# Head pairs' features as two 64-row products, three feature banks, and a shared projection bank

### What is the reference?

```python
def _L0_attn_ref(x, Wq, bq, Wk, bk, Wv, bv, Wproj, bproj, wq_feat, wk_feat):
    q = (x @ Wq + bq).reshape(b, n, H, DH)
    k = (x @ Wk + bk).reshape(b, n, H, DH)
    v = (x @ Wv + bv).reshape(b, n, H, DH)
    q_prime = jnp.exp(jnp.einsum('bnhd,df->bnhf', q, wq_feat))
    k_prime = jnp.exp(jnp.einsum('bnhd,df->bnhf', k, wk_feat))
    k_sum = k_prime.sum(axis=1)
    D_inv = 1.0 / (jnp.einsum('bnhf,bhf->bnh', q_prime, k_sum) + 1e-06)
    context = jnp.einsum('bnhf,bnhd->bhfd', k_prime, v)
    out = jnp.einsum('bnhf,bhfd,bnh->bnhd', q_prime, context, D_inv)
    return out.reshape(b, n, H * DH) @ Wproj + bproj
...
x = x + attn(layernorm(x))
x = x + ffn(layernorm(x))     # relu(y @ w1[e] + b1[e]) @ w2[e] + b2[e], e = argmax(mean(y) @ Wr + br)
```

### Which lines change?

A feature step handles a pair of heads at once: four products of 64 rows and 256 columns, the even head's from rows 0 to 63 and the odd head's from rows 64 to 127, in alternation, instead of products of 128 rows with zeros in half of them. Each head's 512 columns go to one bank of a ring of three; a bank belongs to a head and no longer to a token tile. The third bank comes from the projections: the streams b = 0 and 1 share one bank CY, in a new order of parts (PLAN_A) with a list of its own for VectorE (EVICT_A), and with waits on the other stream's eviction. The output projection uses CX[1] for all four of its results. The names PC become PX and PY, and one of the four banks of the feed-forward part is PF[2]. The remaining lines of the diff are renamings.

```diff
-    PF = ctx.enter_context(nc.psum_tensor("pf", [128, 1024], F32))
+    PF = [ctx.enter_context(nc.psum_tensor(f"pf{i}", [128, 512], F32)) for i in range(3)]
     PA = ctx.enter_context(nc.psum_tensor("pa", [128, 1024], F32))
-    PC = [ctx.enter_context(nc.psum_tensor(f"pc{i}", [128, 1024], F32)) for i in range(2)]
-    CX = [PC[i][:, 0:512] for i in range(2)]
-    CY = [PC[i][:, 512:1024] for i in range(2)]
-    bX = [PC[0][:, 0:512], PC[0][:, 512:1024]]
-    bY = [PC[1][:, 0:512], PC[1][:, 512:1024]]
+    PX = [ctx.enter_context(nc.psum_tensor(f"px{i}", [128, 512], F32)) for i in range(2)]
+    PY = ctx.enter_context(nc.psum_tensor("py", [128, 512], F32))
+    CX = [PX[i][:, :] for i in range(2)]
+    CY = PY[:, :]
+    bX = [PX[0][:, :], PX[1][:, :]]
+    bY = [PY[:, :], PF[2][:, :]]
...
-    PLAN_A = [[(0, 1)], [(1, 1)], [(0, 2)], [(1, 2)], [(0, 6)], [(1, 6)], [(0, 5)], [],
-              [(1, 5)], [(0, 7)], [(1, 7)], [(0, 4)], [(1, 4)], [(0, 3)], [(1, 3)], []]
+    PLAN_A = [[(0, 1)], [(1, 1)], [(0, 2)], [(0, 6)], [(1, 2)], [(1, 6)], [(0, 7)], [(0, 5)],
+              [(1, 7)], [(0, 3)], [(0, 4)], [(1, 5)], [(1, 4)], [], [(1, 3)], []]
+    EVICT_A = [[], [], [(0, 2)], [], [(1, 2)], [], [], [(0, 7)],
+               [], [(0, 3)], [(0, 4)], [(1, 7)], [(1, 4)], [], [(1, 3)], []]
...
-              (2, 0, 4), (2, 4, 6), None, (2, 6, 8), (3, 0, 4), (3, 4, 8), None, None]
+              (2, 0, 4), (2, 4, 8), None, None, (3, 0, 4), (3, 4, 8), None, None]
...
+    def evictions(T, k):
+        return EVICT_A[k] if T < 2 * NG else plan(T, k)
...
-            act.activation(qk[f % 4][:, h * 512:h * 512 + 512], PF[:, h * 512:h * 512 + 512],
+            act.activation(qk[f % 4][:, h * 512:h * 512 + 512], PF[hf % 3][:, :],
                            AF.Exp).then_inc(s_exp, 1)
...
-                bank, sn, done = CY[b], snap[b][0], s_c11[b]
+                bank, sn, done = CY, snap[b][0], s_c11[b]
...
-            dve.scalar_tensor_tensor(dst, (CX if half == 0 else CY)[1], 1.0, dst,
+            dve.scalar_tensor_tensor(dst, CX[1], 1.0, dst,
...
-                for b, n in plan(T, 2 * i) + plan(T, 2 * i + 1):
+                for b, n in evictions(T, 2 * i) + evictions(T, 2 * i + 1):
...
-                if proj and i in (0, 2, 5, 6):
-                    residual(u_p, {0: 0, 2: 1, 5: 2, 6: 3}[i])
+                if proj and i in (0, 2, 4, 6):
+                    residual(u_p, {0: 0, 2: 1, 4: 2, 6: 3}[i])
...
-        def feat_k(hf):
-            f, tt = hf // 2, hf % 2
+        def feat_k(f):
             g, p, half = f // 16, (f % 16) // 2, f % 2
-            if hf % 32 == 0:
+            if f % 16 == 0:
                 for b in range(2):
                     pe.wait_ge(s_c11[b], 2 * g + 1)
                     pe.wait_ge(s_c12[b], 2 * g + 1)
                     pe.wait_ge(s_c21[b], 2 * g + 1)
                     pe.wait_ge(s_c22[b], 2 * g + 1)
-            if hf >= 2:
-                pe.wait_ge(s_exp, hf - 1)
-            c = half * 256 + tt * 128
-            pe.matmul(PF[:, tt * 512:tt * 512 + 512], KT[g % 2][:, p, c:c + 128],
-                      wkf[:, :], start=True, stop=True).then_inc(s_ft, 1)
+            if f >= 1:
+                pe.wait_ge(s_exp, 2 * f - 1)
+            for tt in range(2):
+                for par in range(2):
+                    c = half * 256 + tt * 128
+                    r = slice(64 * par, 64 * par + 64)
+                    i_f = pe.matmul(PF[(2 * f + par) % 3][:, tt * 256:tt * 256 + 256],
+                                    KT[g % 2][r, p, c:c + 128],
+                                    wkf[r, par * 256:par * 256 + 256], start=True, stop=True,
+                                    skip_group_check=True)
+                    if tt == 1:
+                        i_f.then_inc(s_ft, 1)
...
-            for par in range(2):
+            for tt in range(2):
                 for c in range(2):
                     o = (P % 2) * 512 + (par * 2 + c) * 65
-                    w = tt * 512 + par * 256 + c * 128
+                    w = par * 512 + tt * 256 + c * 128
...
-        def feat_q(hf):
-            f, par = hf // 2, hf % 2
+        def feat_q(f):
             u, p = (f - FB) // 8, f % 8
             g = u // 2
-
-
-            if p % 2 == 0 and par == 0:
+            if p % 2 == 0:
                 if u % 2 == 0:
                     s_rdy = s_c11[0] if p < 4 else s_c21[0]
                 else:
@@ -1181,13 +1190,17 @@
                 pe.wait_ge(s_rdy, 2 * NG + 2 * g + (1 if p % 4 == 0 else 2))
             if f == FB:
                 pe.wait_ge(s_pconst, 32)
-            pe.wait_ge(s_exp, hf - 1)
+            pe.wait_ge(s_exp, 2 * f - 1)
+            t0 = (u % 2) * 256
             for c in range(2):
-                t0 = (u % 2) * 256
-                i_f = pe.matmul(PF[:, par * 512 + c * 256:par * 512 + c * 256 + 256],
-                                wqf[:, par * 256 + c * 128:par * 256 + c * 128 + 128],
-                                KT[g % 2][:, p, t0:t0 + 256], start=True, stop=True)
-            i_f.then_inc(s_ft, 1)
+                for par in range(2):
+                    r = slice(64 * par, 64 * par + 64)
+                    i_f = pe.matmul(PF[(2 * f + par) % 3][:, c * 256:c * 256 + 256],
+                                    wqf[r, par * 256 + c * 128:par * 256 + c * 128 + 128],
+                                    KT[g % 2][r, p, t0:t0 + 256], start=True, stop=True,
+                                    skip_group_check=True)
+                    if c == 1:
+                        i_f.then_inc(s_ft, 1)
...
             elif n == 2:
                 if T in (0, 1):
                     pe.wait_ge(s_wk[3] if T == 0 else s_wv[1], 16)
-                if T >= 1:
-                    pe.wait_ge(s_c12[b], T)
+                if b == 1:
+                    pe.wait_ge(s_c11[0], T + 1)
+                elif T > 2 * NG:
+                    pe.wait_ge(s_c12[0], T)
+                elif T >= 1:
+                    pe.wait_ge(s_c12[1], T)
...
             elif n == 5:
-                pe.wait_ge(s_c11[b], T + 1)
+                if b == 1:
+                    pe.wait_ge(s_c12[0], T + 1)
+                elif T < 2 * NG:
+                    pe.wait_ge(s_c11[1], T + 1)
+                else:
+                    pe.wait_ge(s_c11[0], T + 1)
...
-            if n < 2 and lo == 0:
+            if n == 0 and lo == 0:
                 pe.wait_ge(s_wp, 16)
                 pe.wait_ge(s_c21[1], 2 * NG)
-                pe.wait_ge(s_c12[1], 2 * NG)
             elif lo == 0:
-                pe.wait_ge(s_res, n - 1)
+                pe.wait_ge(s_res, n)
             for dc in range(lo, hi):
-                i_p = pe.matmul((CX if half == 0 else CY)[1],
+                i_p = pe.matmul(CX[1],
...
-                if 0 <= hf < 2 * FB:
-                    feat_k(hf)
-                elif 2 * FB <= hf < 4 * FB:
-                    feat_q(hf)
+                if k % 2 == 0 and 0 <= hf < 2 * FB:
+                    feat_k(hf // 2)
+                elif k % 2 == 0 and 2 * FB <= hf < 4 * FB:
+                    feat_q(hf // 2)
```

More of the change, by code:

```diff
@@ L739, in chain_kq @@
                 dve.wait_ge(s_sA[b], T + 1)
-                bank, sn, done = CY[b], snap[b][0], s_c11[b]
+                bank, sn, done = CY, snap[b][0], s_c11[b]
             elif n == 3:
                 dve.wait_ge(s_sB[b], T + 1)
-                bank, sn, done = CY[b], snap[b][1], s_c12[b]
+                bank, sn, done = CY, snap[b][1], s_c12[b]
             elif n == 7:
@@ L746, in chain_kq @@
                 dve.wait_ge(s_sC[b], T + 1)
-                bank, sn, done = CY[b], snap[b][2], s_c22[b]
+                bank, sn, done = CY, snap[b][2], s_c22[b]
             else:
@@ L779, in chain_v @@
             dve.scalar_tensor_tensor(V[T // 2 % 2][:, t, h:h + 8, 0:64],
-                                     CY[b].rearrange("p (h k) -> p h k", k=64), 1.0,
+                                     CY.rearrange("p (h k) -> p h k", k=64), 1.0,
                                      sn.rearrange("p (h k) -> p h k", k=64),
@@ L940, in dve_prog @@
         dve.wait_ge(s_rpe, 1)
-        c = mark(dve.tensor_copy(dsc[:, 64:72], PF[:, 0:8]))
+        c = mark(dve.tensor_copy(dsc[:, 64:72], PF[0][:, 0:8]))
         dve.wait_ge(s_d, c)
@@ L949, in dve_prog @@
         dve.wait_ge(s_rpe, 2)
-        c = mark(dve.scalar_tensor_tensor(dsc[:, 80:88], PC[0][:, 0:8], 1.0 / SEQ, brep[:, :],
+        c = mark(dve.scalar_tensor_tensor(dsc[:, 80:88], PX[0][:, 0:8], 1.0 / SEQ, brep[:, :],
                                           ALU.mult, ALU.add))
@@ L1139, in feat_k @@
                     pe.wait_ge(s_c22[b], 2 * g + 1)
-            if hf >= 2:
-                pe.wait_ge(s_exp, hf - 1)
-            c = half * 256 + tt * 128
-            pe.matmul(PF[:, tt * 512:tt * 512 + 512], KT[g % 2][:, p, c:c + 128],
-                      wkf[:, :], start=True, stop=True).then_inc(s_ft, 1)
+            if f >= 1:
[10 more added lines that the diff above has]
```

(17 more changed lines are left out.)

### What does the profiler show before the change?

How to read it: one execution, slowest core, us unless ns; L and a number is a source line. 1 busy time by engine, 2 the same in 40 slices (tenths; PEclk the granted TensorE clock), 3 DMA queues, 4 the chain that set the end, 5 groups by cost and what they waited for, 6 DMA issues and landing times.

```text
span 2954.8 us, 57477 instructions; the slowest of 8 cores (2823.3 to 2954.8 us)
## 1 busy us (share of the span) xinstructions
PE 2843.3 (96%) x18008; PEld 1556.2 (53%) x18338; DVE 1543.6 (52%) x3099; ACT 1215.4 (41%) x2117; POOL 558.5 (19%) x306
## 2 busy tenths in 40 slices
PE   4999999989999999699999999998999999999999
PEld 2666666667777777344444444443444444444443
DVE  5666666456666766656554555556333333333332
ACT  2777777777777777444444444442000000000000
POOL 1111111014444444410000000002111111111120
PEclk9999999999999999999999999999998888888888
DMA  9766555557888886965624443557554343434342
GB/s 204 200 141 147 150 137 123 119 141 196 218 214 217 219 222 197 215 142 137 143 86 118 118 115 93 130 135 200 177 172 157 128 157 128 158 127 159 126 162 80
DMA packets 349663, 458.63 MB, mean 155 GB/s; under 512 B 210352, under 2 KB 282304, under 8 KB 337088
## 3 DMA queue, kind: packets, MB, share of 16 engines
q1 hardware_dynamic: 327568, 395.41, 47.9%
q0 software_dynamic: 12592, 25.97, 6.2%
q10 hardware_dynamic: 9216, 33.56, 2.8%
HBM read 249.64 MB, written 180.36 MB: 146 GB/s over the span
## 4 chain that ended last, share of the span: by engine, by line
PE 94%; issue 2%; DVE 2%; DMA 2%; ACT 1%; SPq 0%; DVEq 0%; ACTq 0%; POOLq 0%
PE pc L1341 22%; PE pc L1270 13%; PE pc L1386 13%; PE pc L1396 13%; PE pc L1288 7%; PE pc L1262 7%; PE pa L1396 4%; PE pf L1187 4%; PE pa L1341 4%; PE pf L1143 3%; PE pa L1207 2%; PE pa L1163 2%; ACT arena L535 1%; DMA arena<-w,idxw 0%; DMA arena<-arena 0%
## 5 line engine op out<-in xcount | busy, mean ns | idle before, releaser
L535 ACT ACTIVATE arena<-pf 128x512 bf16<-128x512 f32 x1024 | 601.3, 595 | 261.0 <-PE pf L1187 148.2
L1341 PE MATMUL pc<-arena 128*128 128x512 bf16 x3010 | 682.1, 380 | 17.3 <-DMA arena<-w,idxh 12.7
L1341 PEld LDWEIGHTS pc<-arena 128*128 128x128 bf16 x3072 | 300.7, 98 | 378.2 <-issue 18.0
L1270 PE MATMUL pc<-arena 128*128 128x256 bf16 x3584 | 464.2, 273 | 36.9 <-DMA arena<-arena 33.5
L1090 DVE SCALAR_TENSOR_TENSOR arena<-pc,arena 128x512 f32<-128x512 f32 x192 | 132.8, 692 | 531.9 <-PE pc L1386 341.6
L1386 PE MATMUL pc<-arena 128*128 128x512 bf16 x1505 | 396.3, 424 | 8.8 <-DVE arena L1090 6.3
L1270 PEld LDWEIGHTS pc<-arena 128*128 128x128 bf16 x3584 | 349.7, 98 | 98.7 <-issue 35.0
L1396 PE MATMUL pc<-arena 128*128 128x512 bf16 x1506 | 394.2, 422 | 5.1 <-DMA arena<-w,idxw 2.3
L995 DVE SCALAR_TENSOR_TENSOR arena<-pc,arena 128x512 bf16<-128x512 f32 x256 | 176.8, 691 | 285.1 <-ACT arena L628 161.9
L1557 POOL TENSOR_TENSOR arena<-arena,ctxT 128x1024 f32<-128x1024 f32 x64 | 158.3, 2493 | 718.2 <-DMA arena<-x1scr 718.2
L1386 PEld LDWEIGHTS pc<-arena 128*128 128x128 bf16 x1536 | 163.3, 106 | 231.3 <-issue 187.0
(11 more groups left out here) (106 smaller groups left out, 2861.4 us busy)
## 6 DMA issues: line engine op xcount, KB each, us to landing
arena<-x SPq DMA_DIRECT2D x64, 1024.0 KB, 7.0
hscr<-arena SPq DMA_DIRECT2D x128, 512.0 KB, 3.3
arena<-hscr SPq DMA_DIRECT2D x64, 1024.0 KB, 6.7
x1scr<-arena SPq DMA_DIRECT2D x32, 1024.0 KB, 5.8
out<-arena ACTq DMA_DIRECT2D x64, 512.0 KB, 5.9
arena<-x1scr SPq DMA_DIRECT2D x31, 1024.0 KB, 10.5
xqscr<-arena SPq DMA_DIRECT2D x16, 1792.0 KB, 8.8
arena<-xqscr SPq DMA_DIRECT2D x16, 1792.0 KB, 12.1
```

What stands on the lines that cost most here:

```text
L535: act.activation(qk[f % 4][:, h * 512:h * 512 + 512], PF[:, h * 512:h * 512 + 512], AF.Exp).then_inc(s_exp, 1)
L1270: i_m = pe.matmul(bank[:, jj * 256:(jj + 1) * 256], wt[:, dc, c:c + 128], xt[:, dc, :], start=(first and dc == 0 and jj == 0), stop=(dc == ...
L1341: i_m = pe.matmul(bank, wt[:, dc, :], mv[:, dc, :], start=(first and dc == 0), stop=(dc == 3), skip_group_check=True)
```

### How fast was the old version?

| what | value |
|---|---|
| time, median of 3 runs | 2828.72 us (2827.34 to 2831.23) |
| profiled execution's own time and span | 2954.8 us, slowest core 0; the cores of the other die span 2823.3 to 2829.0 us |
| mean granted TensorE clock | 0.943 to 0.948 on cores 0 to 3, 0.992 to 0.994 on cores 4 to 7 |
| page, core 0, share of the span | PE 96%, PEld 53%, DVE 52%, ACT 41%, POOL 19% |
| core 5, 200 to 600 us (keys, values) | PE 400.00 us busy, DVE 238.20, ACT 295.23, clock 1.00 |
| core 5, 600 to 1200 us (mostly queries) | PE 590.06 us busy, DVE 403.61, ACT 433.20, clock 1.00 |
| core 5, 2200 to 2820 us (feed-forward) | PE 619.05 us busy, DVE 239.76, ACT 0, clock 1.00 |

### What happened to the run time?

Change in run time: +1.1%.

The changed kernel takes 2861.38 us (median; 2855.77 to 2862.35), against 2828.72 us before: ratio 1.011, 95% interval 1.0097 to 1.0123. It is slower by about 33 us.

A forecast was written before the change was run, and what follows sets the result against it. TensorE was taken to bound both stages the change touches, so its savings would show until ScalarE or the shared bank takes over. Sum: 2829 - 109 + 45 + 10 = 2775 us, range 2715 to 2860.

The forecast's parts named there:

- the changes of shape: TensorE, feature products: the array changes shape twice per pair, 1024 times, at an estimated 40 to 50 ns each, about 45 us back.
- the output projection: Output projection in one bank: two slots between its results, so it costs nothing.
- the shared bank: Keys' and values' streams wait for each other's evictions at one bank: 0.3 us in each of 32 units, 10 us.
- The term of 109 us less for running side by side: Feature products of two heads in different rows: a pair costs 0.21 instead of 0.43 us, over 512 pairs 109 us less.
- The sentence on the slower side: Strongest way to slower: row tiles don't overlap, every shape change costs about 50 ns, about 2890 us; chance of slower 0.22.

### Why was the prediction wrong?

The prediction was 2775 us, faster, with 2715 to 2860 as its range; the kernel takes 2861.4 us, 33 us more than before. The main cause: the 64-row feature products bring almost nothing, since a change between 64-row and 128-row products costs TensorE about 0.1 us each way, and the bank that they need costs 38 us elsewhere. With all 128 rows put back in the changed kernel it takes 2868.0 us, 6.6 us more than with 64: that is about what the 64-row products are worth, and banks and order alone cost 38 us against before. Of the 86 us between forecast and measurement, the changes of shape make 57 (102 instead of 45), the output projection 20 (instead of none) and the shared bank 7.5 (17.5 instead of 10).

- Right: the two heads' products run side by side. A pair's four products stand for 0.32 us; with all four taken from rows 0 to 63, so that they can't overlap, they stand for 0.54 us and the kernel takes 2955.5 us. The term of 109 us less for running side by side was sized well: it is 0.21 us for each of 512 pairs.
- Wrong, the decisive step, the price of a change between 128-row and 64-row products: "I estimate 40 to 50 ns each, somewhat under one 98 ns weight load". It reasoned that only part of a load is exposed. The trace after shows a delay of a whole load on both sides: the first weights of a 128-row product used to be loaded 0.21 us ahead of it and are now loaded when it starts. (Whether the time is that load or the emptying of the array ahead of it, no run separates.) Leaving a 64-row group costs 0.11 us (0.32 us for 0.21 us of columns), entering one 0.09 us (0.34 us of context products, before 0.25). Over 1024 changes that is 102 us, not 45. With twice as many changes of shape the changed kernel takes 2988.3 us, 127 us more, and the timeline has 0.21 us more for each of 512 pairs, 108 us; the rest is waiting.
- Wrong: the output projection "has two slots between its results and costs nothing". With that part of the change alone the kernel takes 2849.0 us, about 20 us more than before. The two slots hold only while there are queries to project. In the last two token blocks nothing stands between two results, and seven waits for VectorE's residual addition take 8.2 us. In the query stage the change also moved a quarter of a result (two of its eight products, 0.43 us) out of slot 11 of a unit's 16 slots (0 to 15) into slot 9, ahead of an attention group. In the changed kernel the next gap between two attention groups then is 0.32 + 0.88 = 1.20 us (from 816.08 us). VectorE's quotient, for which the next attention waits, needs 1.27 us (816.25 to 817.52 us) although VectorE was idle ahead of it. Attention waits for quotients 12.2 us in all, before 1.9, and 12.0 us with the output projection changed alone.
- Wrong in mechanism, and about half in size: the shared bank was given 10 us for its evictions. With it and its order of parts alone the kernel takes 0.62% more, about 17.5 us. On core 5, between 40 and 640 us, the waits for evictions of the projections grow only from 1.5 to 5.3 us. The larger part is 10.9 us of idle time, 0.66 to 0.80 us at the start of each of 15 token groups, where the kernel before has none (in the changed kernel it is 8.3 us). The profile puts nearly all of it down to ScalarE (14.1 us in 22 waits, before 4.2 us in 9), but the exponential that the product needs was over 1.00 to 1.14 us before the product starts, where a true wait for one ends 0.14 us after it. It appears where the new order leaves two slots without a projection part close together and the next feature product has nine semaphore waits ahead of it; in the middle of a group, with the same slots, a single wait and no copy of values on ScalarE, there is none.
- The parts add up: 20 + 17.5 = 37.5 us for output projection and shared bank, each measured alone, and 38 us for both with the three feature banks; less 6.6 us for the 64-row products this makes 31 of the 33 us measured. The forecast's own sum with the measured terms, 2829 - 109 + 102 + 20 + 17.5, is 2859.5 us.
- The sentence on the slower side named products that don't overlap, with 2890 us. The direction came true, the way did not: the products overlap and the changes of shape are twice as dear.

What stays open is what holds the first feature product of a token group. In the changed kernel one starts at 469.25 us, about 0.6 us after the exponential that it needs (the second of these three, so over at about 468.6 us):

```profile
467.54 1.57 ACT L541 ACTIVATE arena<-pf 128x512 bf16<-128x512 f32 x3
```

The passing of its nine semaphore waits (eight for evictions long over, one for the exponential), with no work queued ahead on TensorE, would fit what the traces show, but no run takes the waits away. The 6.6 us are at the edge of what the runs can tell.

### What carries over to other kernels?

Products of half height side by side should pay only when many stand together: here each group holds 0.21 us of gain and two changes of shape take 0.2 us of it. By an estimate from these two figures, which no run tried, groups of two pairs would gain 0.42 - 0.20 = 0.22 us each, 56 us over 256 groups, against 38 us for the bank. Price a bank that is taken from elsewhere at the stages that give it up, and above all at the end of the pipeline, where the work that hid an eviction runs out. An order of parts is judged by what happens in its thin slots, not by TensorE's sum. And the engine that a profile names for a wait is checked against the program: here the exponential named had been over for up to 1.14 us.

### What did the runs show of the hardware?

- A change between 128-row and 64-row products costs TensorE 0.09 us on entering and 0.11 us on leaving (granted clock 1.00 in these stretches), about the 98 ns that one weight load takes in the trace, and it does so even if all the 64-row products use the same rows (0.54 us for 0.43 us of columns, and 0.35 us for the context or attention products ahead, against 0.25).
- Two 64-row products in different rows and different banks overlap in full: two of 256 columns stand for 0.22 us and four for 0.32 us, so two more add 0.10 us, the columns of one.
- The four weight loads of a pair, 93 ns each, lie within 0.11 us in the trace, and within 0.33 us when all four go to the same rows; a load of 128 rows takes 98 ns.
- A feature product that waits for an exponential starts 0.14 us after its end (eight times at the end of the keys' and values' stage, before and with the shared bank alone).
